# Attention passes of a four-layer graph network: scans instead of a doubling tree on VectorE, one wide matmul per node tile on TensorE

**Profile.** How to read it: one execution, slowest core, us unless ns; L and a number is a source line. 1 busy time by engine, 2 the same in 40 slices (tenths; PEclk the granted TensorE clock), 3 DMA queues, 4 the chain that set the end, 5 groups by cost and what they waited for, 6 DMA issues and landing times.

```text
span 5779.0 us, 73039 instructions
## 1 busy us (share of the span) xinstructions
PE 2348.9 (41%) x16765; PEld 1645.5 (28%) x16765; DVE 3664.6 (63%) x10668; ACT 2651.3 (46%) x7239; POOL 3225.5 (56%) x3166
## 2 busy tenths in 40 slices
PE   4555595444444344444434444442100000003799
PEld 1111244433433243343324433332100000001544
DVE  8999896666666566666656666666555555556311
ACT  5666403766666176666617666663111111110200
POOL 0000004777777577777757777774677777773000
PEclk8999987777777577777757777775555555556899
DMA  4333551444444244444423444442465566553276
GB/s 139 131 130 131 186 200 39 123 118 121 120 120 119 66 114 121 121 120 120 120 68 108 120 120 119 120 114 67 175 221 217 216 229 220 219 215 124 105 260 214
DMA packets 323034, 824.63 MB, mean 143 GB/s; under 512 B 87998, under 2 KB 234410, under 8 KB 307950
## 3 DMA queue, kind: packets, MB, share of 16 engines
q1 hardware_dynamic: 217214, 597.69, 27.4%
q0 software_dynamic: 102192, 221.85, 16.6%
q10 hardware_dynamic: 3392, 2.75, 0.2%
HBM read 360.65 MB, written 461.39 MB: 142 GB/s over the span
## 4 chain that ended last, share of the span: by engine, by line
POOL 31%; issue 17%; DMA 11%; DVE 10%; PE 10%; ACT 9%; DVEq 0%; ACTq 0%; POOLq 0%; SPq 0%
POOL big L595 30%; DMA big<-table,src_win 9%; ACT hT L728 6%; PE psT L841 5%; ACT big L754 1%; PE psY L1024 1%; ACT hT L734 1%; DVE big L1490 1%; PE psY L994 1%; DVE lane_x L1265 1%; DVE top_b L1447 1%; DVE big L1486 1%; DVE far_b L1444 1%; DMA big<-A_d 1%; PE psY L942 1%
## 5 line engine op out<-in xcount | busy, mean ns | idle before, releaser
L595 POOL DMA_INDIRECT big<-table,src_win x2968 | 3033.0, 1022 | 966.9 <-issue 860.5
L956 PE MATMUL psY<-big,hT 128*128 128x140 bf16 x12600 | 1213.0, 269 | 1563.5 <-ACT hT L734 1560.6
L956 PEld LDWEIGHTS psY<-big,hT 128*128 128x128 bf16 x12600 | 1058.5, 120 | 1718.4 <-ACT hT L734 1587.4
L728 ACT ACTIVATE hT<-src_bc,node_c 128x128 bf16<-128x128 f16 x4200 | 1292.6, 388 | 84.6 <-DMA src_bc<-pe_src_d 84.3
L1479 DVE SCALAR_TENSOR_TENSOR big<-big,keep_win 128x132 f32<-128x132 f32 x2184 | 782.1, 358 | 78.5
L1486 DVE SCALAR_TENSOR_TENSOR big<-big,keep_win 128x256 f32<-128x256 f32 x784 | 374.4, 478 | 539.2 <-ACT big L754 525.9
L568 POOL DMA_INDIRECT start_ad<-big,start_i x75 | 77.2, 1029 | 968.5 <-DVE big L1377 953.9
L734 ACT ACTIVATE hT<-hT 128x640 bf16<-128x640 bf16 x840 | 590.4, 722 | 0.0
L753 ACT ACTIVATE big<-big 128x896 f32<-128x896 f32 x112 | 106.3, 950 | 963.8 <-DMA big<-table,src_win 963.8
L982 PE MATMUL psL<-ident,big 128*128 128x128 f32 x4 | 1.1, 427 | 1170.0 <-DVE big L1490 1170.0
L1434 DVE TENSOR_TENSOR e_b<-big 128x56 f32<-128x56 f32 x168 | 36.8, 219 | 689.7 <-DMA big<-table,src_win 679.8
(11 more groups left out here) (299 smaller groups left out, 3435.9 us busy)
## 6 DMA issues: line engine op xcount, KB each, us to landing
rows<-big SPq DMA_DIRECT2D x112, 1792.0 KB
rows<-big SPq DMA_DIRECT2D x168, 952.0 KB
big<-A_d SPq DMA_DIRECT2D x18, 6400.0 KB, 19.4
A_d<-big SPq DMA_DIRECT2D x396, 200.0 KB, 1.9
big<-table,src_win POOLq DMA_INDIRECT x2968
src_bc<-pe_src_d SPq DMA_DIRECT2D x168, 32.0 KB
table<-big SPq DMA_DIRECT2D x15, 350.0 KB, 3.2
big<-A_d SPq DMA_DIRECT2D x3, 1600.0 KB, 7.2
```

What stands on the lines that cost most here:

```text
L595: pool.indirect_dma_start(out=rows[:, k, p.gather_at:p.gather_at + p.table_w], out_offset=None, in_=table, in_offset=bass.IndirectOffsetOn ...
L728: ins = nc.scalar.activation(is_src[:, t, P:P + n], src_bc[:, s % 2, 0:n], ACT.Square, bias=node_c[:, t:t + 1], scale=-1.0)
L956: ins = nc.tensor.matmul(psY[k][:, 0:p.table_w], is_src[:, t, k * P:(k + 1) * P], table_s[:, t, c, 0:p.table_w], start=(t == 0 and c == 0) ...
```

**Old kernel.**

| what | value |
|---|---|
| median of 3 runs | 5790.06 us (5772.88 to 5796.57) |
| profiled execution, its own time | 5780.84 us |
| its span | 5779.0 us |
| DVE (VectorE) busy | 3664.6 us, 63% |
| POOL (GpSimd) busy | 3225.5 us, 56% |
| ACT (ScalarE) busy | 2651.3 us, 46% |
| PE (TensorE) matmul busy | 2348.9 us, 41% |

**Reference program.**

```python
def _layernorm(x, axis=-1, eps=1e-05):
    m = jnp.mean(x, axis=axis, keepdims=True)
    v = jnp.var(x, axis=axis, keepdims=True)
    return (x - m) / jnp.sqrt(v + eps)
...
        def _gat_layer(h, src, dst, Ws, Wd, a_s, a_d, bias):
            N = h.shape[0]
            xs = (h @ Ws).reshape(N, H, C)
            xd = (h @ Wd).reshape(N, H, C)
            alpha_s = jnp.sum(xs * a_s, axis=-1)
            alpha_d = jnp.sum(xd * a_d, axis=-1)
            e = alpha_s[src] + alpha_d[dst]
            e = jax.nn.leaky_relu(e, NEG_SLOPE)
            emax = jax.ops.segment_max(e, dst, num_segments=N)
            ex = jnp.exp(e - emax[dst])
            denom = jax.ops.segment_sum(ex, dst, num_segments=N)
            alpha = ex / (denom[dst] + EPS)
            msg = xs[src] * alpha[:, :, None]
            out = jax.ops.segment_sum(msg, dst, num_segments=N)
            return out.reshape(N, H * C) + bias
...
    edge_index = jnp.stack([src, dst])
    h = jnp.maximum(_layernorm(x, axis=-1), 0.0)
    x = x + _L0_gnn_ref(h, L0_gnn_W, L0_gnn_b, src, dst)
    h = jnp.maximum(_layernorm(x, axis=-1), 0.0)
    x = x + _L1_gnn_ref(h, edge_index, L1_gnn_Ws, L1_gnn_Wd, L1_gnn_att_s, L1_gnn_att_d, L1_gnn_b)
    h = jnp.maximum(_layernorm(x, axis=-1), 0.0)
    x = x + _L2_gnn_ref(h, edge_index, L2_gnn_M_w, L2_gnn_M_b, L2_gnn_U_w, L2_gnn_U_b, L2_gnn_bn_gamma, L2_gnn_bn_beta)
    h = jnp.maximum(_layernorm(x, axis=-1), 0.0)
    x = x + _L3_gnn_ref(h, edge_index, L3_gnn_W1_neigh, L3_gnn_W1_root, L3_gnn_b1, L3_gnn_W2_neigh, L3_gnn_W2_root, L3_gnn_b2)
    return x
```

**Change tried.** The running maximum of a group was found by a doubling tree over edge distances 1, 2, 4 and 8 (eight instructions), four scans, one per head, and a copy. It is now found by two scans over 64 elements that hold all four heads, one backward and one forward, with a copy between them; the tiles are laid out head by head, and ScalarE writes the links between edges into a new tile `links` in each window. Waits of VectorE on its own earlier instructions used values computed from the round; they now use constants, and the semaphore is cleared at the end of each group. Each of the 13 accumulation steps over 132 columns becomes two over 66. For each node tile TensorE runs one matmul of 3 x 140 columns instead of three of 140 that accumulate, into two PSUM banks by turns; the three parts are added by VectorE with a `reduce_sum`, in place of ScalarE's copy. The three tables of longer distances that were prepared at the start are gone.

```diff
-GAT_SMALL = 19
+GAT_LOGITS = 2
...
-        self.group_updates = {GAT: self.steps + 1, PNA: 2 * self.steps}[kind]
+        self.group_updates = {GAT: 2, PNA: 2 * self.steps}[kind]
...
-        keep_all = sb("keep", [P, 2, LANE + 1])
-        keep = keep_all[:, :, 0:LANE]
+        keep = sb("keep", [P, 2, LANE])
...
-        span8 = sb("span8", [P, LANE], BF16)
-        e_b = sb("e_b", [P, 15, H])
-        top_b = sb("top_b", [P, 14, H])
-        far_b = sb("far_b", [P, 14, H])
-        m_b = sb("m_b", [P, 15, H])
-        d_b = sb("d_b", [P, 15, H])
+        e_b = sb("e_b", [P, H, 16])
+        top_b = sb("top_b", [P, H, 16])
+        m_b = sb("m_b", [P, H, 16])
+        d_b = sb("d_b", [P, H, 15])
+        links_all = sb("links", [P, SLOTS * H * 16 + 1])
...
-        cw_p = psH[:, 0:15 * H].rearrange("p (k h) -> p k h", h=H)
+        cw_p = psH[:, 0:15 * H].rearrange("p (h k) -> p h k", h=H)
+
+        links = links_all[:, 0:SLOTS * H * 16].rearrange("p (s h k) -> p s h k", h=H, k=16)
...
+                    if p.kind == GAT:
+                        nc.scalar.copy(links[:, z, :, 1:15], keep[:, 1, at].unsqueeze(1).broadcast_to([P, H, p.steps]))
                     nc.scalar.copy(keep_win[:, z, :, 0:p.steps], keep[:, :, at]).then_inc(keep_rdy, 1)
...
-                def fetch(rnd, s, final=False):
-                    if not p.by_pe or final and s == SLOTS:
-                        return
-                    act.wait_ge(fetched, rnd * SLOTS + (p.pe_groups0 + s + 1))
-                    z = s % SLOTS
-                    if type(rnd) is not int or rnd > 0 or s >= SLOTS:
-                        act.wait_ge(updated, p.updated(rnd - 1, s))
-                    rows = gathered_rows(p, z)
-                    for k in range(p.by_pe):
-                        ins = nc.scalar.copy(rows[:, p.by_dma + k, p.gather_at:p.gather_at + p.table_w],
-                                             psY[k][:, 0:p.table_w])
-                    ins.then_inc(fetched_rdy, 1)
+                def one_hots_read(rnd, s, final=False):
+                    if p.by_pe and not (final and s == SLOTS):
+                        act.wait_ge(fetched, rnd * SLOTS + (p.pe_groups0 + s + 1))
...
-                        act.wait_ge(small, rnd * (GAT_SMALL * SLOTS) + (p.small0 + GAT_SMALL * s + 16))
+                        act.wait_ge(logits_rdy, rnd * (GAT_LOGITS * SLOTS) + (p.logits0 + GAT_LOGITS * (s + 1)))
                         nc.scalar.activation(cw_p, d_b[:], ACT.Exp).then_inc(exp_rdy, 1)
-                        fetch(rnd, s + 1, final)
+                        one_hots_read(rnd, s + 1, final)
...
-                    act.wait_ge(ad_scattered, 16 * NT * (g + 1))
-                    fetch(0, 0)
+                    one_hots_read(0, 0)
...
                 def fetch(rnd):
                     for s in range(SLOTS):
-                        for k in range(p.by_pe):
-                            if type(rnd) is not int or rnd > 0 or s > 0:
-                                if k == 0:
-                                    pe.wait_ge(fetched_rdy, rnd * SLOTS + (p.pe_groups0 + s))
-                            for t in range(NT):
-                                if k == 0:
-                                    pe.wait_ge(is_src_rdy, rnd * (p.hots * SLOTS)
-                                               + (p.hots0 + p.hots * s + t * p.hots // NT + 1))
-                                for c in range(3):
-                                    ins = nc.tensor.matmul(psY[k][:, 0:p.table_w], is_src[:, t, k * P:(k + 1) * P],
-                                                           table_s[:, t, c, 0:p.table_w],
-                                                           start=(t == 0 and c == 0), stop=(t == NT - 1 and c == 2))
+                        if type(rnd) is not int or rnd > 0 or s > 1:
+                            pe.wait_ge(fetched_rdy, rnd * SLOTS + (p.pe_groups0 + s - 1))
+                        for t in range(NT):
+                            pe.wait_ge(is_src_rdy, rnd * (p.hots * SLOTS) + (p.hots0 + p.hots * s + t * p.hots // NT + 1))
+                            ins = nc.tensor.matmul(psY[s % 2][:, 0:3 * p.table_w], is_src[:, t, 0:P],
+                                                   table_s[:, t, :, :].rearrange("p c w -> p (c w)"),
+                                                   start=(t == 0), stop=(t == NT - 1))
                         ins.then_inc(fetched, 1)
...
-                link(v.tensor_scalar(same[:, 1, :], same[:, 0, :], -0.5, 2 * BIG, ALU.add, ALU.mult))
-
-                link(v.memset(e_b[:, 14, :], -BIG))
-                link(v.memset(keep_all[:, 1, LANE:LANE + 1], -BIG))
-                for i in range(1, 4):
-                    n = 2 ** (i - 1)
-                    link(v.memset(spans[i][:, LANE - n:LANE], -BIG))
-                    ins = v.tensor_tensor(spans[i][:, 0:LANE - n], spans[i - 1][:, 0:LANE - n],
-                                          spans[i - 1][:, n:LANE], ALU.min)
-                    if i < 3:
-                        link(ins)
-                ins.then_inc(lanes_rdy, 1)
+                v.tensor_scalar(same[:, 1, :], same[:, 0, :], -0.5, 2 * BIG, ALU.add, ALU.mult)
+                v.memset(e_b[:], -BIG)
+                v.memset(links_all[:], -BIG).then_inc(lanes_rdy, 1)
...
                     if p.by_pe:
+                        dve.wait_ge(fetched, rnd * SLOTS + (p.pe_groups0 + s + 1))
+                        v.reduce_sum(rows[:, p.by_dma, 0:p.table_w],
+                                     psY[s % 2][:, 0:3 * p.table_w].rearrange("p (c w) -> p w c", c=3),
+                                     mybir.AxisListType.X).then_inc(fetched_rdy, 1)
                         dve.wait_ge(fetched_rdy, rnd * SLOTS + (p.pe_groups0 + s + 1))
                     dve.wait_ge(gathered[s], p.gathered(rnd))
                     dve.wait_ge(keep_rdy, rnd * SLOTS + (p.groups0 + s + 1))
                     kw = keep_win[:, s, :, :]
                     if p.kind == GAT:
-                        s0 = p.small0 + GAT_SMALL * s
-                        sat = rnd * (GAT_SMALL * SLOTS)
-
                         def after(n):
-                            dve.wait_ge(small, sat + (s0 + n))
+                            dve.wait_ge(chained, n)
 
                         edges = bass.ds(rnd * (SLOTS * p.steps) + s * p.steps, p.steps)
 
-                        e = e_b[:, 0:p.steps, :]
-                        v.tensor_tensor(e, rows[:, :, GATW:GATW + H], ad_lane[:, edges, :], ALU.add).then_inc(small, 1)
+                        def flat(a):
+                            return a.rearrange("p h k -> p (h k)")
+
+                        def by_edge(a):
+                            return a.rearrange("p h k -> p k h")
+
+                        e, m = e_b[:, :, 1:15], m_b[:, :, 1:15]
+                        chain_of = links_all[:, 64 * s:64 * s + 65]
+                        v.tensor_tensor(by_edge(e), rows[:, :, GATW:GATW + H], ad_lane[:, edges, :], ALU.add).then_inc(chained, 1)
                         after(1)
-                        v.scalar_tensor_tensor(e, e, NEG_SLOPE, e, ALU.mult, ALU.max).then_inc(small, 1)
-
-                        frm = e_b
-                        for i in range(4):
-                            far = 2 ** i
-                            n = p.steps + 1 - far if i == 0 else p.steps - far
-                            linked = spans[i][:, bass.ds(rnd * (SLOTS * p.steps) + s * p.steps, n)]
-                            after(2 + 2 * i)
-                            v.tensor_tensor(far_b[:, 0:n, :], frm[:, far:far + n, :], over_heads(linked, H),
-                                            ALU.min).then_inc(small, 1)
-                            after(3 + 2 * i)
-                            v.tensor_tensor(top_b[:, 0:n, :], frm[:, 0:n, :], far_b[:, 0:n, :], ALU.max).then_inc(small, 1)
-                            frm = top_b
-                        after(10)
-
-                        for h in range(H):
-                            v.tensor_tensor_scan(m_b[:, 1:15, h], kw[:, 1, :], top_b[:, :, h], m_b[:, 0, h:h + 1],
-                                                 ALU.min, ALU.max).then_inc(small, 1)
-                        after(14)
-
-                        v.scalar_tensor_tensor(d_b[:, 0, :], m_b[:, 0, :], kw[:, 1, 0:1], m_b[:, 1, :],
-                                               ALU.min, ALU.subtract).then_inc(small, 1)
-                        v.tensor_tensor(d_b[:, 1:15, :], e, m_b[:, 1:15, :], ALU.subtract).then_inc(small, 1)
+                        v.scalar_tensor_tensor(e, e, NEG_SLOPE, e, ALU.mult, ALU.max).then_inc(chained, 1)
+                        after(2)
+
+
+                        v.tensor_tensor_scan(flat(top_b[:])[:, ::-1], chain_of[:, 1:65][:, ::-1], flat(e_b[:])[:, ::-1], 0.0,
+                                             ALU.min, ALU.max).then_inc(chained, 1)
+                        after(3)
```

(39 more changed lines are left out.)

**After the run.** The edit hardly moved the run time (+0.44%).

| | median | runs |
|---|---|---|
| kernel before | 5789.85 us | 10 (5772.88 to 5798.15) |
| changed kernel | 5815.59 us | 10 (5808.11 to 5823.54) |

The ratio is 1.0044, with a 95% interval of 1.0034 to 1.0055: the change costs about 25.7 us. The profiled executions are 31 us apart in span.

What follows compares the result with a forecast made beforehand. GpSimd's gathers were taken to bound the attention passes. Savings of 1.7 and 1.5 us a pass, 10 us for three, plus 2 us at the start, took 12 us off 5790: 5778 us, range 5757 to 5797.

Steps and rivals of the forecast that it cites:

- the ends of the passes: End of each attention pass, nothing left to gather, VectorE's chain exposed: 3.2 us saved a pass, 10 us for three.
- GpSimd sets the pace in the attention passes: Attention passes: gathers and their issue fill 801.7 of 800 us; 13 gathers at 1.25 us give a group some 16.3 us.
- What VectorE does inside the loop can't touch GpSimd's pitch: Attention loop: 13 gathers per group remain, so work taken from VectorE, TensorE and ScalarE should only lengthen their idle time.
- Two interleaved half-width chains hide latency: Accumulation steps at the end of each pass: 0.39 us a step becomes about 0.27, saving 1.5 us a pass.
- Logits to exponential: End of each pass: two 64-element scans replace tree and four scans, 3.52 us becomes 1.8 us, 1.7 saved.
- Fewer tables at the start: Start of the kernel: preparing fewer tables may save another 2 us, a guess that no row carries.
- The way to a slower kernel: VectorE's narrower operations and PSUM reading disturb GpSimd's issue: 0.02 us on 2184 gathers adds 44 us, 5822 us; over 0.5% slower: 0.06.

Runs made afterwards that it cites:

- the repeat: Second runs, on one chip, of the unedited changed kernel (5815.48 us, ratio 1.0034) and of it with full-width steps (5794.13 us, 1.0002), ratios against the kernel before.

**Why the prediction was wrong.**

The prediction said 5778 us, 12 us less than before; the changed kernel took 5815.6 us, 25.7 us more (ratio 1.0044, 1.0034 to 1.0055), outside the range of 5757 to 5797 us. The main cause: half-width accumulation steps that read two tensors from SBUF made GpSimd's gathers longer, by 36.3 us over the three attention passes, and GpSimd sets the pace there; the ends of the passes gave 8.0 us back.

**GpSimd sets the pace in the attention passes: right.** In 800 us of the attention passes its gathers and the 0.30 us ahead of each fill everything, before and after: 607.2 + 194.5 us and 609.2 + 191.7 us. VectorE's idle time before its first logit operation grew there from 200.3 to 287.8 us and bought nothing.

**What VectorE does inside the loop can't touch GpSimd's pitch (the 1.25 us from one gather to the next), so the loop costs nothing: wrong, and this is the step that failed.** The same gathers took 969 instead of 952 ns, and the three passes from first to last gather 2794.5 us instead of 2758.2 us, 36.3 us more. The growth lies in the gathers that run while VectorE adds up the steps: 1018 ns in the mean where it was 966 ns; those that touch no step have a mean of 954 ns in both kernels. With the steps alone put back to full width the passes fell to 2761.2 and 2759.6 us; timed with the changed kernel on one chip, that kernel took 5794 against 5815 us (1.0002 and 1.0034 of the kernel before). With the half-width steps kept just as dense, but their products read from PSUM, no gather within steps was over 970 ns and the passes took 2743.2 us. So both parts of the cause are shown: steps of half width, and that each reads two tensors from SBUF. Waits on constants, the scans, the wide matmuls and the `reduce_sum` stayed in both of those kernels, so none of them does the harm by itself. Something of the change adds to it, though, as half-width steps put alone into the kernel before cost only 9.9 us (see what stays open).

The Trainium skill, SBUF — State Buffer, section "Who interferes with whom", says that a VectorE instruction with two SBUF inputs contends with a GpSimd instruction that reads SBUF, because its second input comes through the read interface that the two share. The trace agrees in kind: the gather reads its row numbers from `src_win` in SBUF, and it is the second SBUF operand whose removal ended the harm. That a port is the place of it is the Trainium skill's statement; the runs show only which operands do it.

The trace of the kernel before had the warning, in a pass that the prediction didn't look at. In its PNA pass VectorE does steps with two SBUF operands by turns, 0.4 us apart without a gap. All gathers on the profile's page, and parts of that pass's timeline:

```profile
L595 POOL DMA_INDIRECT big<-table,src_win x2968 | 3033.0, 1022 | 966.9 <-issue 860.5
...
4603.91 0.95 POOL L595 DMA_INDIRECT big<-table,src_win  x1 [0.30 <-issue]
...
4608.08 0.48 DVE L1486 SCALAR_TENSOR_TENSOR big<-big,keep_win 128x256 f32<-128x256 f32 x1
4608.48 0.48 DVE L1490 SCALAR_TENSOR_TENSOR big<-big,keep_win 128x256 f32<-128x256 f32 x1
...
4608.91 1.25 POOL L595 DMA_INDIRECT big<-table,src_win  x1 [0.30 <-issue]
...
4610.47 2.47 POOL L595 DMA_INDIRECT big<-table,src_win  x1 [0.30 <-issue]
...
5174.21 7.61 POOL L595 DMA_INDIRECT big<-table,src_win  x1 [0.30 <-issue]
...
5180.52 0.47 DVE L1490 SCALAR_TENSOR_TENSOR big<-big,keep_win 128x256 f32<-128x256 f32 x1
```

The gather at 4603.91 us meets no step and takes 0.95 us; those at 4608.91 and 4610.47 us meet steps and take 1.25 and 2.47 us. The one at 5174.21 us takes 7.61 us and ends at 5181.82 us, 0.82 us behind the last step of the run beside it. Of the 17 gathers of this pass that take over 2.6 us, 16 end like that, so such a gather waited until the whole run of steps was over. Over that pass gathers that no step touches have a mean of 953 ns, those that steps overlap for 0.7 us or more, each step counted, 1447 ns. The profile page's mean of 1022 ns for all gathers, beside 952 ns in the stretch that was read, said that something makes them longer elsewhere. The change turned the attention steps into this pattern, two chains by turns. The prediction's sentence that no row shows VectorE in GpSimd's pitch was true of the rows chosen and false of the trace.

**Two interleaved half-width chains hide latency, 1.5 us a pass: wrong.** 26 half steps took 5.23 us where 13 full ones took 5.06 us. Full steps wait for each other and start 0.39 us apart. Independent steps start 0.40 us apart at 256 columns and 0.198 us apart at 66. Between these two points a column costs about 1.04 ns (0.197 us over 190 columns), which leaves about 0.13 us that each instruction costs whatever its width (an estimate from two widths). By the same estimate an independent step of 132 columns would take about 0.27 us. The prediction had 0.27 us for a pair of half steps, a figure that no row gave, and so it left out the second instruction. Twice 0.198 us is what one dependent full step cost: the latency that was hidden was paid as a second instruction.

**Logits to exponential, 1.7 us a pass: right.** It took 1.84 us instead of 3.52 us at the end of all three passes. The ends of the passes, from the last gather to the first gather of node rows, gained 8.0 us together, where 10 us were expected. 5.0 us of it are the logits; 3.7 us are a shorter time from the last gather's start to the first logit operation (2.6 to 2.7 us in each pass, where it was 2.9, 4.35 and 4.35 us), which the prediction had not counted and no run explains. The steps and the wait for a store gave some of it back.

**Fewer tables at the start, 2 us: not seen.** GpSimd's first scatter came 2.1 us later, and the trace already has the first edge lookups 0.65 us later before any of the changed code; no run isolates the rest.

**The way to a slower kernel** that the prediction named, 0.02 us more on each of 2184 gathers for 5822 us, is what happened: 0.0166 us on each (36.3 us over 2184), less the 8 us at the ends. Of its two reasons the narrower operations held. The new reading of PSUM did not: it stayed in the kernel with full-width steps, whose passes were within 3 us of those before. A kernel slower by over 0.5% was given a chance of 6%. The measured 0.44% still lies in the band of within 0.5%, which had 80%, but on its slow side, and the trace before had rows that bear on that side.

**What stays open.** Put into the kernel before alone, half-width steps made the passes 2771.1 us, only 9.9 us over the changed kernel with full-width steps, at the same spacing of 0.198 us. In the changed kernel half-width steps cost 25 us (on one chip), so more than half of it comes only together with something else of the change.

A part of the answer is phase, the time from the start of the last step to the start of the gather. With full-width steps in the changed kernel, 96 of the 97 gathers that started 99 to 131 ns behind a step were over 1000 ns, and none of the other 439 within steps (in the repeat 96 of 97, and none of 440). With half-width steps a new step starts twice as often. There none of the 23 gathers that started 132 ns or more behind a step was over 995 ns, and 144 of the 146 that started 66 to 98 ns behind one were. A changed chain ahead of the steps can shift that phase, but no run varied it alone, and it is not the whole answer: of the gathers that started within 33 ns behind a half-width step 62% were over 1000 ns in the changed kernel (43% in the repeat) and 29% in the kernel before with half-width steps.

With each half-width step made to wait for the one just before it, a gather within steps lost less (a mean of 969 ns), but the steps lasted 8.24 us and met more gathers; how the harm depends on the gap between steps was not measured apart. The changed kernel with full-width steps should be some 9 us faster than the kernel before by the ends of its passes (50.4 us in place of 59.8 us); the intervals of its two ratios, 0.9997 (0.9976 to 1.0018) and 1.0002 (0.9987 to 1.0017), are too wide to show it, and the kernel before wasn't traced beside them.

**What to carry to other kernels.**

Where GpSimd's indirect DMAs set the pace, compare the duration of those that run beside each kind of VectorE instruction with that of the rest, in every pass of the kernel, before calling VectorE's work free: an instruction stream off the critical path can stretch the one on it. Try one PSUM operand in a long run of two-tensor VectorE instructions beside such DMAs; here that took the mean gather within steps from 1018 and 1006 ns, in two traces of the changed kernel, to 944 ns in one trace. Look at single durations too, not only at means: a few gathers that wait out a whole run of steps hide in them. Splitting a dependent instruction in two to overlap the halves pays only when the latency that it hides is more than the fixed cost of the second instruction, here, by estimate, 0.12 us (0.39 less 0.27 us) against 0.13 us.

**What the runs showed of the hardware that was not expected.**

- An indirect gather on GpSimd took 0.94 to 0.95 us alone, apart from a few near the start of a pass (1.5 to 3.4 us in both kernels). Those that were lengthened beside 66- or 132-column VectorE steps with two SBUF operands took 0.98 to 1.10 us, much less than the whole run of steps that they overlapped.
- Beside 256-column steps by turns (PNA pass of the kernel before) 157 gathers took 1.2 to 1.3 us, 53 some 2.5 us and 16 from 2.9 to 7.6 us. Those 16 end 0.82 us behind the last of a run of back-to-back steps: a gather can be held for a whole run, here up to 18 steps.
- The same dense steps with one operand in PSUM left all 550 gathers within them under 970 ns.
- Whether 132-column steps lengthen a gather hangs on when it starts, to some tens of ns. In the changed kernel with full-width steps 96 of the 97 gathers that started 99 to 131 ns behind the start of a step were over 1000 ns, and none of the other 439. In the kernel before the stretch is wider: all 89 that started 99 to 164 ns behind one, and 3 of the other 473.
- The PNA pass, which no kernel changed, took 1174 us in the two traces of the result and 1182 to 1197 us in the six of the experiments. The difference is in its gathers, with a mean of 1195 ns in the first two and 1204 to 1224 ns in the six; what makes that differ from trace to trace is open. So times of kernels that didn't run beside each other are not to be compared at the level of 0.3%.
